# One of every 54 edge tiles of a two-layer graph network fetched row by row by SyncE and ScalarE, and the radial parts loaded in one DMA per block

### What does this kernel compute?

```python
# layer 0: s, v are the parts of x; e0, e1 those of edge_attr_4
ss, vv = (s[src], v[src])
out0 = C0 * (ss * e0 @ W1 + dot * INV3 @ W2)          # dot = sum_i vv * e1
m_agg = jax.ops.segment_sum(m, dst, num_segments=n)   # m = [out0, C1 * (p3 + p4 + p5)]
return x + jax.nn.relu(h)                             # h = m_agg times Ws, Wv
# layer 1: l0, l1 are the new x times W_l1_0, W_l1_1
h = jax.nn.relu(edge_length_embedded @ W_fc1 * (1.0 / np.sqrt(N_BASIS))) * RELU_GAIN
w = h @ W_fc2 * (1.0 / np.sqrt(N_RADIAL))
y0, y1 = l0[edge_src], l1[edge_src]
m0 = w0 * y0 * e0
m1 = (w1 * y0)[:, :, None] * e1[:, None, :]
s0 = jax.ops.segment_sum(m0, edge_dst, num_segments=N) * inv
# around each layer
x = _layernorm(x + layer(x, ...))
```

### What does the change do?

Each run of 54 tiles has one tile more that GpSimd doesn't gather: in layer 0 this makes three of 54 (two are picked as before), in layer 1 one of 54. The tile's 128 rows are fetched one by one: SyncE fetches 72 and ScalarE 56, each with a DMA of its own whose address is a row number read from SBUF into a register, four numbers in one load. The fetches are spread over the run by the table SLOTS. The block that holds the tile has a buffer of its own, gat_run. Apart from this, load_radial loads the radial parts of a block in one DMA of 90 rows, where three DMAs loaded 60 rows, and fc1 has 90 rows to match.

```diff
+BY_SP, BY_ACT = range(2)
+ROWS = (72, 56)
+LEFT_OUT = (K, 1)
...
+SLOTS = (
+    (slots((0, 0, 16), (0, 1, 12), (1, 0, 16), (1, 1, 12), (2, 0, 16)),
+     slots(*((n, q, 4) for n in range(RUN) for q in range(U) if n < 2 or q < 2))),
+    (slots(*((n, q, 8 if n < 2 and q == 1 else 4) for n in range(RUN) for q in range(U) if n < 2 or q < 4)),
+     slots(*((n, q, 8 if (n, q) == (0, 0) else 4) for n in range(RUN) for q in (0, 2, 3, 4, 5) if n < 2 or q < 4))),
+)
...
-        fc1 = sb("fc1", [6 * NB, NR], BF16)
+        fc1 = sb("fc1", [9 * NB, NR], BF16)
...
-        rad = [carve(BE // 2, 6 * NB).bitcast(BF16) for _ in range(U)]
+        rad = [carve(BE // 2, 9 * NB).bitcast(BF16) for _ in range(U)]
+        gat_run = by_edge_tile(D)
+        row_idx = [carve(n, 1).bitcast(I32) for n in ROWS]
...
+        def gat_of(pick, q):
+
+            return gat_run if picking(pick, q) else gat[q]
...
+        def row_numbers(engine, by, layer, i, pick):
+
+            lo = (0, ROWS[BY_SP])[by]
+            engine.dma_start(row_idx[by], a["src"][bass.ds(i * 2 + PICK_HALF, 1), lo:lo + ROWS[by], H - 1:H].rearrange("o p t -> o (p t)"),
+                             allow_slow_non_contiguous=True)\
+                  .then_inc(row_idx_loaded[layer][by], 16)
+
+        def fetch_rows(engine, by, layer, i, pick, point, table, freed):
+
+            lo, n = SLOTS[layer][by].get((pick[0], point), (0, 0)) if pick is not None else (0, 0)
+            if n and lo == 0:
+                wait_apart(engine, row_idx_loaded[layer][by], pick[1] * 16 + 16)
+                wait_apart(engine, freed, i * U)
+            for m in range(lo, lo + n, 4):
+                _, rows = nc.values_load_multi_w_load_instructions(
+                    row_idx[by][0:1, m:m + 4], engines=[(SP, ACTIVATION)[by]], min_val=0, max_val=N - 1,
+                    skip_runtime_bounds_check_because="an edge's source is a node")
+                for e, row in enumerate(rows, (0, ROWS[BY_SP])[by] + m):
+                    engine.dma_start(gat_run[e:e + 1, K - 1, :], table[bass.ds(row, 1), :]).then_inc(rows_landed[layer][by], 16)
+
+        def wait_rows(engine, layer, pick):
+
+            for by in (BY_SP, BY_ACT):
+                wait_apart(engine, rows_landed[layer][by], pick[1] * (16 * ROWS[by]) + 16 * ROWS[by])
+
+        def gather_block(pool, i, q, first, table, loaded, landed, freed, pick, tiles=range(K)):
             h = q // 3
             if q % 3 == 0:
                 wait_apart(pool, loaded[h], i * 16 + 16)
             if not first:
 
                 wait_apart(pool, freed, i * U + (q + 1 - U))
-            for k in range(skipped, K):
+            for k in tiles:
                 t = q % 3 * K + k
-                pool.indirect_dma_start(gat[q][:, k, :], None, table, bass.IndirectOffsetOnAxis(idx[h][:, t:t + 1], 0)).then_inc(landed[q], 16)
+                pool.indirect_dma_start(gat_of(pick, q)[:, k, :], None, table, bass.IndirectOffsetOnAxis(idx[h][:, t:t + 1], 0)).then_inc(landed[q], 16)
...
-            for lo, n in ((0, 3), (3, 2), (5, 1)):
-                sp.dma_start(dst[lo * NB:(lo + n) * NB, :], rad_dram[bass.ds(c, 1), 0:n].rearrange("o m b e -> (o m b) e"))\
-                  .then_inc(semaphore, 16)
+            sp.dma_start(dst,
+                         rad_dram[bass.ds(c, 1), :].rearrange("o m b e -> o (m b) e").to_broadcast([3, 3 * NB, BE])).then_inc(semaphore, 16)
...
                     if pick is not None and pick[0] == 0:
                         sp.dma_start(pick_idx, a["src"][bass.ds(i * 2 + PICK_HALF, 1)].rearrange("o p t -> (o p) t")[:, 2 * K:2 * K + PICKED])\
                           .then_inc(pick_idx_loaded, 16)
+                        row_numbers(sp, BY_SP, 0, i, pick)
                     if not last:
-                        refill_indices(sp, i, 0, idx_loaded[0], gathered[0], pick)
+                        refill_indices(sp, 0, i, 0, pick)
+                        fetch_rows(sp, BY_SP, 0, i, pick, 0, a["x"], summed[0])
                     else:
                         sp.wait_ge(pick_done, PICK_CREDIT + RUNS * len(GROUPS))
                         for n, t in enumerate(LAST):
...
                             nodes0.store(sp, tile - 1)
                         nodes0.load(sp, tile, a["x"])
                     if not last:
-                        refill_indices(sp, i, 1, idx_loaded[0], gathered[0], pick)
+                        refill_indices(sp, 0, i, 1, pick)
                     radial_out(i)
                     if not last:
                         radial_in(i + 1)
+                        fetch_rows(sp, BY_SP, 0, i, pick, 1, a["x"], summed[0])
                     if last and tile is not None:
                         nodes0.store(sp, tile)
                 def ending():
                     for s in range(U):
-                        sp.wait_ge(gathered[0][s], landed_by(ITERS - 1 - (s >= LASTQ), s, None))
+                        sp.wait_ge(gathered[0][s], landed_by(0, ITERS - 1 - (s >= LASTQ), s, None))
                     for h in range(2):
                         sp.dma_start(idx[h][:], a["src"][h]).then_inc(idx_loaded[1][h], 16)
                     sp.wait_ge(rad_stored, 48 * ITERS)
...
                     if last:
                         for n, t in enumerate(LAST):
                             nodes1.load(sp, t, pre_dram, n)
+                    if pick is not None and pick[0] == 0:
+                        row_numbers(sp, BY_SP, 1, i, pick)
                     for q in blocks(last):
 
                         if not (first and q < 3) and not (last and q >= LASTQ - 3):
                             sp.wait_ge(hid_lin_done, i * U + (q - 2))
                             load_radial(sp, rad[(q + 3) % U], i * U + (q + 3), rad_loaded[(q + 3) % U])
                         if q % 3 == 2 and not last:
-                            refill_indices(sp, i, q // 3, idx_loaded[1], gathered[1], ())
+                            refill_indices(sp, 1, i, q // 3, pick)
                         if q == 2 and tile is not None:
                             if not early(tile, 1):
                                 nodes1.store(sp, tile - 1)
                             nodes1.load(sp, tile, pre_dram)
+                        fetch_rows(sp, BY_SP, 1, i, pick, q, y_dram, z_ready)
                     if last and tile is not None:
                         nodes1.store(sp, tile)
                 def ending():
...
-                                gather_block(pool, b * RUN + (n + 1), q, False, table, loaded, landed, freed,
-                                             PICKED if table is not y_dram and picking((n, b), q) else 0)
+                                gather_block(pool, b * RUN + (n + 1), q, False, table, loaded, landed, freed, (n, b),
+                                             range(K - LEFT_OUT[layer]) if picking((n, b), q) else range(K))
...
                                 if n < len(GROUPS):
                                     load_group(pick[1], n)
                             if g == 1:
+                                row_numbers(act, BY_ACT, 0, i, pick)
                                 wait_apart(act, pick_spread_done, pick[1] + 1)
                                 act.activation(pick_src, pick_spread, ACT.Copy).then_inc(pick_src_set, 1)
                         if tile is not None:
...
                             if q == 4:
                                 nodes0.copy_y(act, tile)
                                 nodes0.clear(act, tile)
+                        fetch_rows(act, BY_ACT, 0, i, pick, q, a["x"], summed[0])
                         if picking(pick, q):
                             wait_apart(act, pick_done, picks_before(pick[1], len(GROUPS)))
-                            act.activation(gat[U - 1][:, 0:PICKED, :], pick_out, ACT.Copy).then_inc(pick_out_set, 1)
+                            act.activation(gat_run[:, 0:PICKED, :], pick_out, ACT.Copy).then_inc(pick_out_set, 1)
 
                 def ending():
                     for n, t in enumerate(LAST):
...
                     act.activation(hid[s], banks[2][0:NR, 0:BE], ACT.Relu, scale=RELU_SCALE).then_inc(hid_done, 1)
 
                 relu(0, 0)
+                act.wait_ge(nodes0.y_stored, 16 * NT)
 
                 def body(i, first, last, tile, pick):
+                    if pick is not None and pick[0] == 0:
+                        row_numbers(act, BY_ACT, 1, i, pick)
                     for q in blocks(last):
                         c, s = i * U + q, q % 2
                         if not (last and q == LASTQ - 1):
                             relu(c + 1, 1 - s)
                         if tile is not None and q == 1:
                             nodes1.stage_sums(act, tile, added=(added[1], i * U))
+                        fetch_rows(act, BY_ACT, 1, i, pick, q, y_dram, z_ready)
                         if tile is not None and q == 4:
                             nodes1.root(act, tile)
                 def ending():
...
```

(86 more changed lines are left out.)

### Where does the old version spend its time?

The page is one execution under the profiler, slowest core; times in us unless marked ns, Lnnn a source line. Parts: engine busy times, 40 slices in busy tenths (PEclk is TensorE's granted clock), DMA queues, the critical chain, the costliest instruction groups (busy, mean ns, idle before and its releaser), DMA issues.

```text
span 3885.3 us, 121831 instructions
## 1 busy us (share of the span) xinstructions
PE 3593.0 (92%) x41545; PEld 3180.9 (82%) x41545; DVE 2433.5 (63%) x6163; ACT 509.8 (13%) x1191; POOL 2912.2 (75%) x3079
## 2 busy tenths in 40 slices
PE   7888889899999999999799999999999999999998
PEld 6888778888888888888687777777788888888887
DVE  6656556556666666666465566655566666666665
ACT  2000000001111111111111111111122221222122
POOL 7777777777777777777677777777777777777776
PEclk9999999999999999999899999999999999999999
DMA  6555555555555555555333333333333333333333
GB/s 169 141 136 141 136 140 140 140 137 150 151 149 152 147 149 148 153 147 149 86 78 78 79 78 78 79 78 78 79 84 87 85 85 87 85 85 85 86 85 75
DMA packets 508924, 436.28 MB, mean 112 GB/s; under 512 B 163464, under 2 KB 459378, under 8 KB 508626
## 3 DMA queue, kind: packets, MB, share of 16 engines
q0 software_dynamic: 147360, 251.69, 26.6%
q10 hardware_dynamic: 185546, 112.77, 10.6%
q1 hardware_dynamic: 175935, 70.68, 7.7%
HBM read 410.72 MB, written 24.06 MB: 112 GB/s over the span
## 4 chain that ended last, share of the span: by engine, by line
POOL 40%; issue 25%; PE 22%; DMA 7%; SPq 2%; DVE 2%; ACTq 1%; DVEq 1%; POOLq 1%; ACT 1%
POOL work L268 40%; PE psum_all L1075 10%; PE psum_all L323 5%; PE psum_all L327 4%; DMA work<-in_x,idx 3%; PE psum_all L457 2%; DMA work<-y_dram,idx 1%; DMA work<-in_src 1%; SPq L760 1%; DMA idx<-in_src 1%; DVEq L192 1%; DMA work<-in_x 1%; DVE work L282 0%; PE psum_all L476 0%; ACT work L416 0%
## 5 line engine op out<-in xcount | busy, mean ns | idle before, releaser
L268 POOL DMA_INDIRECT work<-y_dram,idx x1563 | 1482.7, 949 | 495.1 <-issue 445.0
L268 POOL DMA_INDIRECT work<-in_x,idx x1507 | 1428.5, 948 | 459.5 <-issue 431.6
L323 PE MATMUL psum_all<-work 128*128 128x128 f32 x6252 | 939.8, 287 | 224.0 <-DVE work L313 98.1
L323 PEld LDWEIGHTS psum_all<-work 128*128 128x128 f32 x6252 | 807.4, 194 | 380.0 <-DVE work L313 167.5
L1075 PE MATMUL psum_all<-work 128*128 128x160 f32 x5488 | 872.6, 309 | 0.2
L1075 PEld LDWEIGHTS psum_all<-work 128*128 128x128 f32 x5488 | 774.3, 192 | 19.7 <-issue 2.9
L309 DVE TENSOR_TENSOR work<-psum_all,work 128x384 f32<-128x384 f32 x521 | 290.7, 558 | 639.0 <-DMA work<-y_dram,idx 635.2
L1148 PE MATMUL psum_all<-fc,work 100*128 100x192 f32 x3126 | 650.5, 345 | 0.0
L1148 PEld LDWEIGHTS psum_all<-fc,work 100*128 100x128 f32 x3126 | 496.2, 190 | 90.9 <-issue 90.9
L1301 DVE TENSOR_TENSOR work<-work,psum_all 128x768 f32<-128x768 f32 (+1 forms) x476 | 437.5, 919 | 164.5 <-PE psum_all L1075 152.3
L1008 ACT ACTIVATE work<-psum_all 100x384 f32<-100x384 f32 x521 | 255.1, 490 | 1322.3 <-PE psum_all L1125 1302.4
(11 more groups left out here) (107 smaller groups left out, 1365.9 us busy)
## 6 DMA issues: line engine op xcount, KB each, us to landing
work<-in_x ACTq DMA_DIRECT2D x448, 240.0 KB
work<-y_dram,idx POOLq DMA_INDIRECT x1563
work<-in_x,idx POOLq DMA_INDIRECT x1507
rad_dram<-work SPq DMA_DIRECT2D x261, 45.0 KB
work<-rad_dram SPq DMA_DIRECT2D x521, 22.5 KB
work<-rad_dram SPq DMA_DIRECT2D x521, 15.0 KB
work<-rad_dram SPq DMA_DIRECT2D x521, 7.5 KB
work<-in_radial SPq DMA_DIRECT2D x87, 90.0 KB
```

The costliest lines, as they stand in the source:

```text
L268: pool.indirect_dma_start(gat[q][:, k, :], None, table, bass.IndirectOffsetOnAxis(idx[h][:, t:t + 1], 0)).then_inc(landed[q], 16)
L323: pe.matmul(bank[0].rearrange("p (j n) -> p j n", j=4), rows[:, k, 0:P], hots[:, k, 1:5, :], start=(k == 0), stop=(k == K - 1))
```

### What were the times without the change?

| what | before |
|---|---|
| median of three runs | 3888.38 us |
| the profiled execution's own time | 3887.15 us |
| its span in the profile | 3885.3 us |
| TensorE matmul (PE) busy | 3593.0 us, 92% |
| GpSimd (POOL) busy | 2912.2 us, 75% |
| VectorE (DVE) busy | 2433.5 us, 63% |
| ScalarE (ACT) busy | 509.8 us, 13% |
| mean DMA rate over the span | 112 GB/s |
| chain that ended last | POOL 40%, issue 25%, PE 22%, DMA 7% |

### What was predicted before the run?

GpSimd's gathers, 1.25 us each, were taken to bound the kernel: 56 fewer give at most 70 us, 3818 us. With 12 us taken off for TensorE trailing and the delayed load of x, the forecast was 3831 us, range 3818 to 3890.

### Faster or slower?

New time over old: 1.3027, so slower.

| what | before | after |
|---|---|---|
| median | 3887.93 us | 5064.91 us (4 runs, 5062.51 to 5067.32) |
| ratio | 1 | 1.3027, 95% interval 1.3004 to 1.305 |
| span of the profiled execution | 3885.3 us | 5060.6 us |
| GpSimd busy | 2912.2 us, 75% | 2872.0 us, 57% |
| TensorE busy | 3593.0 us, 92% | 3907.4 us, 77% |

The forecast was 3831 us. The kernel is slower by 1177 us, 30%. The page after has these lines: the chain by engine and by line, and the two groups of gathers, which answer to the earlier trace rows.

What follows compares the result with a forecast made beforehand.

Steps and rivals of the forecast that it cites:

- GpSimd sets the pace, and 56 gathers less are worth 70 us: Both layers: GpSimd's gathers, 1.25 us each, bound the kernel; taking 56 away gives at most 70 us, 3818 us.
- TensorE, 95% busy before: Later half of each layer: TensorE goes to about 97%, still keeps up, but trails the gathers more at the layer's end.
- SyncE's work sums to 50 to 64 us in a run of layer 0 of 63.8 us: Layer 0, 51 gathers a run: SyncE's row DMAs, number loads, stores and other issues fit, barely at the upper end.
- 72 row DMAs with registers: SyncE, a run of layer 0: 0.29 us a DMA plus register work, say 0.38 us each, 27 us in all.
- 18 loads of four numbers: SyncE, a run of layer 0: loads from SBUF at VectorE's 0.61 to 1.41 us each, 11 to 25 us.
- refills, radial stores and load: SyncE, a run of layer 0: nine radial stores at 0.75 us and the other issues make some 12 us.
- Single late refills do no harm: Index buffers: their refills have about two blocks of slack, so single late ones cost nothing.
- the load of x behind the rows costs, with other things, 12 us: SyncE's row fetches ahead of VectorE's load of x, together with TensorE trailing at layer ends, take 12 us off the gain.
- ScalarE has room between its activations of layer 1: Layer 1: ScalarE has room between its activations; no size was given.
- The one DMA for the radial parts lies off the path and frees SyncE: Radial loads: fewer DMAs lie off GpSimd's path and only free SyncE; no size was given.
- The strongest way to the other side: Number loads take 1.4 us or more, SyncE needs 67 us a layer 0 run, refills come late: near 3905 us; slower 0.19.

### Why was the prediction wrong?

**The main cause of the 1177 us is SyncE's queue.** Fetching a row by its own DMA means that SyncE runs a load of row numbers for every four rows (1.13 us) and about 0.42 us of registers and issue for each row. That is 2.8 us for four, 50 us for the 72 rows of a run of 54 tiles, ahead of and between the refills and radial loads on which GpSimd and TensorE wait. With SyncE's single rows replaced by one DMA of 72 neighbouring rows a run, and no row numbers loaded, the kernel took 4112.75 us instead of 5064.91 us; with only ScalarE's replaced it took 5056.64 us, with both replaced 3849.38 us. With every row DMA kept, but the row numbers loaded once a run, it took 4044.18 us.

The loss can be laid out by stage. Of the 28 runs of a layer, 13 lie in its early half and 15 in its late half, where node tiles are finished as well. In layer 0 a run went from 65.0 us to 73.7 us early, which makes 113 us, and to 103.8 us late, which makes 582 us. In layer 1 it went from 67.5 us to 83.1 us early and 85.6 us late, together 474 us. That is 1169 us of the 1177 us.

**GpSimd sets the pace, and 56 gathers less are worth 70 us: this held.** With all rows in two bulk DMAs the kernel was 52 us faster (ratio 0.9867, 0.9851 to 0.9884). The radial parts in one load, in the kernel before, cost 17.6 us by themselves (ratio 1.0045, 1.0028 to 1.0062). If the two add up, that is the 70 us; the intervals leave 56 to 82 us. TensorE, 95% busy before, didn't take over as the bound: in the late half of layer 0 the kernel with the two bulk DMAs still had a gather every 1.26 us.

**SyncE's work sums to 50 to 64 us in a run of layer 0 of 63.8 us, "it fits, though barely at the upper end": the step that failed.** In the early half of layer 0 SyncE's queue needed 73.7 us, for example from 485.4 to 559.1 us. The terms against their measured sizes:

| term of SyncE's run in layer 0 | predicted | measured |
|---|---|---|
| 72 row DMAs with registers | 27 us | 30 us |
| 18 loads of four numbers | 11 to 25 us | 20 us |
| refills, radial stores and load | 12 us | 3 x 5.6 = 17 us |
| start of a run: end of the loop, row numbers | none | about 7 us |

No term was far off, but the others of SyncE's issues were 5 us too small, the turn of a run was left out, and a sum of up to 64 us against 63.8 us was called a fit. The 11 to 25 us went by the least (614 ns) and the median (1407 ns) of VectorE's load, so its median alone already gave the upper end. The 7 us are what 73.7 leaves over the three terms above. Most of it is seen in the chain of waits at the turn of a run: the queue stands for 3.1 us after its last instruction, then waits for the row numbers that it has just asked for.

```profile
555.72 3.13 issue
...
559.68 2.59 DMA work<-in_src
```

In layer 1 no sum was made at all. There SyncE has 50 us of rows beside 18 radial loads and the refills, and a run takes 83.1 us where GpSimd wants 66.3 us; TensorE waited 435 us in all for radial parts. Of the chain from 3000 to 3070 us, SyncE's row DMAs are 26.5%, its loads of numbers 26.5%, its radial loads 18.2% and the issue between them 22.9%.

The trace of the kernel before held a shorter way to the same answer. SyncE waited there for gathers to land for 1158 + 72 us in layer 0 and 821 + 27 us in layer 1. A layer is 29 times three iterations; spread over these, that is 42 us and 29 us, nearly all the waiting of its queue that the profile shows. The 50 us of rows fit into neither. After the change these waits were 53 us in all.

The Trainium skill, "DMA: Bandwidth & Descriptors", section "Latency and other measured facts", gives a floor of about 600 ns for `tensor_load`. The traces agree that it is a floor: 614 ns is the least of VectorE's before, and SyncE's load of four numbers took 1033 ns at the least. The Trainium skill, "Runtime: NRT & Kernel Launch", section "Instruction fetch mechanics", says that a taken branch to a page outside the engine's window of instructions stalls it. The 3.1 us at the end of the loop fit that, and no run here isolates it.

**Single late refills do no harm, and the load of x behind the rows costs, with other things, 12 us: wrong.** The refills were not late singly: GpSimd waited for one 220 times, 800 us in all. And in the late half of layer 0 the row fetches stood ahead of the load of x, VectorE's residual waits for x, the splits of the radial parts follow on VectorE, and SyncE's radial stores wait for the splits before the next rows can start. So SyncE's and VectorE's times add up in a circle, and a run took 103.8 us. With nothing changed but x loaded ahead of the group of 16 rows, it fell to 82.5 us and the kernel to 4715.49 us, 349 us less. The prediction named this order and priced it, with the rest, at 12 us.

**ScalarE has room between its activations of layer 1: this held, but layer 0 was left out.** With SyncE's single rows gone and ScalarE's kept, a gather took 1.27 us in layer 1 and in the early half of layer 0. In the late half of layer 0 it took 1.585 us: there the 56 rows stand between the picked tiles' loads of x and ahead of the node steps, and they cost 263 us (4113 us against 3849 us with both queues' rows in bulk). In the changed kernel as it stands this is hidden behind SyncE: without ScalarE's single rows it was 8 us faster, no more than chips differ by.

**The one DMA for the radial parts lies off the path and frees SyncE: wrong in a small way.** The one DMA replaces three of 0.29 us but takes 0.77 us itself, so SyncE gains little. With this half of the change alone the kernel was 17.6 us slower, and GpSimd's gathers in layer 1 grew from 949 to 959 ns on average, 16 us of busy time. The load writes 90 rows for 60, and the matmul that uses it has 90 rows too. Why some gathers then take 1.1 to 1.3 us stays open; no run varied one of these alone.

**The strongest way to the other side was late refills, with 3905 us.** The mechanism was the right one, late refills behind a full queue, with SyncE at 67 us a run against 73.7 to 103.8 us. It came though its condition didn't: it asked for loads of 1.4 us, and they took 1.13 us. The price took only the excess over 65 us in layer 0 and left out layer 1 and the circle; and 2 us for 28 runs less 35 us is 21 us, which gives 3909 us before any stall.

The granted clock of TensorE fell from 0.98 to 0.85. Where SyncE's rows went as one DMA the mean was 0.946, and with both in bulk 0.964, with the same number of matmuls. It was higher in the kernels in which TensorE had fewer gaps; what it added to the 1177 us was not separated.

### What carries over to other kernels?

Before work is moved to a queue that "is idle", read how long that queue waits in one period, in every stage: here 42 us and 29 us, for 50 us of new work. Where it has to be added up, write down everything the queue does, with the ends of loops and the waits for its own loads, and don't take a sum near the period for a fit: here SyncE was late in every run, and nothing averaged out. A DMA whose address comes from memory costs its share of the load of the address, here 0.28 us of 0.7 us a row: 128 single rows took some 90 us of two queues to save GpSimd 1.25 us. New work on a queue also goes behind what another engine waits for next, not ahead of it; the order alone was worth 349 us here.

### What did the runs show of the hardware that was not expected?

- A DMA of one row of 640 bytes occupied SyncE's queue for 0.23 us, and 0.42 us with its register work; a load of four numbers from SBUF into registers took 1.13 us on SyncE and 1.09 us on ScalarE.
- A DMA with a source that is read three times (90 rows of 768 bytes) took 0.70 to 0.82 us to issue, as long as the radial stores of 96 rows (0.75 us), where each of the three loads of 10 to 30 rows took 0.29 us.
- With one load of 90 rows in place of three with 60, and 90 rows in the matmul that uses them, GpSimd's own gathers were longer: 11 of over 1.0 us in 200 us, for one before. The kernel was slower by 0.45%.
- At the end of a long loop body SyncE's queue stood for 3.1 us with nothing to wait for that the profile shows.
- A row's register work is part of its price: with the row numbers kept in registers a row took 0.33 us of SyncE's queue for 0.42 us.
